# Down weights of the last two tiles scaled on GpSimd into two 16-bit parts, with their products summed in two PSUM banks

**Trace summary.** How to read it: one execution, slowest core, us unless ns; L and a number is a source line. 1 busy time by engine, 2 the same in 40 slices (tenths; PEclk the granted TensorE clock), 3 DMA queues, 4 the chain that set the end, 5 groups by cost and what they waited for, 6 DMA issues and landing times.

```text
span 117.0 us, 2750 instructions; the slowest of 8 cores (115.3 to 117.0 us)
## 1 busy us (share of the span) xinstructions
PE 98.0 (84%) x954; PEld 80.9 (69%) x954; DVE 88.8 (76%) x222; ACT 81.4 (70%) x168; POOL 69.5 (59%) x79
## 2 busy tenths in 40 slices
PE   6940799997899999999969999997999999986500
PEld 6940588896479589678838998885887777664300
DVE  0016999999798965859937786279889999899991
ACT  3001357687556567546999999998889898969740
POOL 7004559999919607117053000899199999999781
PEclk9999555899999999999999999999999999999995
DMA  1999999999999999999600000000000000000004
GB/s 32 195 242 271 296 364 192 223 208 223 187 169 157 159 181 176 187 153 157 131 15 0 6 0 0 0 0 8 0 0 0 0 8 0 0 0 0 8 20 160
DMA packets 6286, 12.07 MB, mean 103 GB/s; under 512 B 256, under 2 KB 2944, under 8 KB 6144
## 3 DMA queue, kind: packets, MB, share of 16 engines
q0 software_dynamic: 2224, 5.51, 30.2%
q1 hardware_dynamic: 3088, 5.24, 15.7%
q10 hardware_dynamic: 960, 1.14, 4.0%
HBM read 16.87 MB, written 0.52 MB: 149 GB/s over the span
## 4 chain that ended last, share of the span: by engine, by line
PE 40%; DVE 22%; ACT 13%; DMA 10%; issue 9%; POOL 2%; ACTq 1%; DVEq 0%; POOLq 0%
PE bank L1108 18%; DMA cols<-columns 10%; PE bank L1016 7%; DVE bn L696 5%; PE bank L1043 5%; ACT y_part L529 4%; PE bank L980 4%; DVE xnT L721 3%; DVE u L762 3%; PE bank L1180 2%; DVE ysum L762 2%; PE bank L1204 2%; DVE g L762 1%; ACT g L529 1%; ACT L544 1%
## 5 line engine op out<-in xcount | busy, mean ns | idle before, releaser
L385 POOL TENSOR_TENSOR ysum<-ysum,y_part 128x1024 f32<-128x1024 f32 (+1 forms) x12 | 25.0, 2084 | 12.0 <-ACT y_part L529 11.0
L1108 PE MATMUL bank<-xnT,gate_up 128*128 128x256 f16 x224 | 30.4, 272 | 2.0 <-ACT y_part L529 0.7
L1108 PEld LDWEIGHTS bank<-xnT,gate_up 128*128 128x128 f16 x224 | 20.8, 97 | 7.0 <-DVE u L762 2.2
L762 DVE SCALAR_TENSOR_TENSOR g<-bank,gate_dq,g 128x256 f32<-128x256 f32 x37 | 17.7, 479 | 9.1 <-PE bank L1108 7.1
L529 ACT ACTIVATE y_part<-bank,down_dq 128x256 f32<-128x256 f32 x42 | 17.2, 484 | 2.2 <-PE bank L1108 2.2
L1108 PE MATMUL bank<-h,down 128*128 128x256 f16 x112 | 16.0, 272 | 2.2 <-DVE ysum L762 0.7
L762 DVE SCALAR_TENSOR_TENSOR u<-bank,up_dq,u 128x256 f32<-128x256 f32 x37 | 17.6, 475 | 0.0
L696 DVE BATCH_NORM_STATS2 bn<-x_rows 128x6 f32<-128x512 f32 x16 | 10.0, 676 | 8.3 <-DMA x_rows<-x 8.3
L980 PE MATMUL bank<-ident,x_rows 128*128 128x128 f32 x64 | 10.4, 311 | 5.9 <-POOL x_rows L326 5.2
L1016 PE MATMUL bank<-xnT,wqkv 128*128 128x256 f16 (+1 forms) x72 | 13.5, 345 | 0.5 <-DVE xnT L721 0.5
L1108 PEld LDWEIGHTS bank<-h,down 128*128 128x128 f16 x112 | 10.3, 97 | 5.1 <-DVE ysum L762 1.7
(11 more groups left out here) (119 smaller groups left out, 184.2 us busy)
## 6 DMA issues: line engine op xcount, KB each, us to landing
x_rows<-x SPq DMA_DIRECT2D x3, 1024.0 KB, 20.5
gate_up<-gate_up_q POOLq DMA_DIRECT2D x1, 2560.0 KB, 33.0
down<-down_q POOLq DMA_DIRECT2D x1, 1792.0 KB, 35.0
x_rows<-x SPq DMA_DIRECT2D x2, 512.0 KB, 9.8
gate_up<-gate_up_q POOLq DMA_DIRECT2D x1, 1024.0 KB, 19.6
wqkv<-wqkv ACTq DMA_DIRECT2D x1, 768.0 KB, 10.3
x_res<-xT SPq DMA_DIRECT2D x1, 512.0 KB, 30.3
wo<-wo SPq DMA_DIRECT2D x1, 256.0 KB, 22.9
```

What stands on the lines that cost most here:

```text
L385: nc.gpsimd.tensor_tensor(ysum[:, js[0]:], ysum[:, js[0]:], y_part[:, tile % Y_RING, js[0]:], ALU.add).then_inc(s["y_added"], 1)
L762: nc.vector.scalar_tensor_tensor(dst, ffn_out(item), scale, dst, ALU.mult, ALU.add).then_inc(s["dve_drained"], 1)
L1108: last = nc.tensor.matmul(ffn_out(item), w, moving, start=(part == 0), stop=(part == 1))
```

**Timings so far.**

| | before |
|---|---|
| time, median of 3 runs | 118.54 us (118.48 to 118.7) |
| the profiled execution: its time | 118.8 us |
| its span on the slowest core | 117.0 us (cores 115.3 to 117.0) |
| busy: PE, DVE, ACT, POOL | 84%, 76%, 70%, 59% |
| last DMA before the tail: `x_res`, issued at 12.1 us | landed 30.3 us later |
| POOL `TENSOR_SCALAR`, 128x512 f32, L326 | x11, mean 784 ns |
| POOL `TENSOR_TENSOR`, 128x256 f32, L399 | mean 726 to 729 ns |
| POOL `h_lo(0)` ends, `add_y(0)` begins | 62.3 us, 73.3 us |

**Task.**

```python
x = L0_attn_x                                   # (1, 2048, 512) f32
xn = layernorm(x)
s = attention(xn, Wqkv, bqkv, Wo, bo)           # one head of width 128, keys: all 2048 rows
Wd[o, i] = down_q[o, i] * down_s[o, i // 128]   # int4 values in [-8, 7], f32 scales; (512, 1792)
# Wg, Wu likewise from gate_q, gate_s and up_q, up_s; (1792, 512)
h = silu(xn @ Wg.T) * (xn @ Wu.T)               # (2048, 1792)
out = x + s * silu(h @ Wd.T)
```

**Modification.** A vector of 1,024 scales (those of tiles 12 and 13) is loaded to all partitions, on the SyncE queue ahead of `x_res`. DVE takes its maximum and makes a power of two from it, POOL multiplies the scales by that power, and later multiplies the integer weights of the two tiles by the scales and splits the result into two 16-bit parts. A down product of these tiles is then three matmuls in place of two. The products of both tiles gather in two PSUM banks, and DVE adds each of the four column blocks to `ysum` once. The order of the last products changes from column pairs to tiles.

```diff
@@ FFN items
     steps.append(down(OT - 4) + down(OT - 3))
-    last = down(OT - 2) + down(OT - 1)
-    last.sort(key=lambda item: item[2] // 2)
-    steps.append(last)
@@ SyncE, between the loads of wo32 and x_res
+            sp.dma_start(down32[:].rearrange("p t h -> p (t h)"), down_rows.partition_broadcast(P)
+                         ).then_inc(s["down_rows_landed"], 16)
@@ GpSimd
+            def fit_down_rows():
+                pool.wait_ge(s["down_rows_landed"], 16)
+                pool.wait_ge(s["down_fit_ready"], 1)
+                nc.gpsimd.tensor_scalar(down32[:], down32[:], fit[:, 4:5], 0.0, ALU.mult, ALU.add
+                                        ).then_inc(s["down_fitted"], 1)
+
+            def make_whole_down():
+                whole = down16[:, WHOLE_FROM:]
+                pool.wait_ge(s["down_landed"], 16)
+                pool.wait_ge(s["down_fitted"], 1)
+                nc.gpsimd.tensor_tensor(down32[:], whole, down32[:], ALU.mult
+                                        ).then_inc(s["down_scaled"], 1)
+                pool.wait_ge(s["down_scaled"], 1)
+                nc.gpsimd.tensor_copy(whole, down32[:]).then_inc(s["down_hi_made"], 1)
+                pool.wait_ge(s["down_hi_made"], 1)
+                nc.gpsimd.tensor_tensor(down_lo[:], down32[:], whole, ALU.subtract
+                                        ).then_inc(s["down_lo_made"], 1)
...
             split_k(2)
+            fit_down_rows()
             split_k(3)
             add_gate_up(0)
             split_k(4)
...
                     h_lo(0)
-
+                    make_whole_down()
@@ ScalarE
             def last_silu(b):
...
-                if b:
-                    act.wait_ge(s["last_h_lo_ready"], b)
-                nc.scalar.activation(silu_of(u_last)[:, b], g32[:, u_last % G_RING, b], ACT.Silu
+                nc.scalar.activation(last_silu_of(b), g32[:, u_last % G_RING, b], ACT.Silu
...
                     last_h_hi(0)
+                    last_silu(1)
                     store_attention(0)
-                    last_silu(1)
...
             for j in range(HT):
-                act.wait_ge(*drained(("y", OT - 1, j)))
+                act.wait_ge(s["y_joined"], j + 1)
@@ VectorE
+            def fit_down():
+                dve.wait_ge(s["down_rows_landed"], 16)
+                chain(nc.vector.reduce_max(down_max[:], down32[:], AX_XY, apply_absolute_value=True))
+                chain(nc.vector.tensor_scalar(bound[:, 4:5], down_max[:], 8.0, None, ALU.mult))
+                powers_of_two(slice(4, 5)).then_inc(s["down_fit_ready"], 1)
+                dve.wait_ge(s["down_fit_ready"], 1)
+                chain(nc.vector.tensor_scalar(unfit[:, 4:5].bitcast(I32), fit[:, 4:5].bitcast(I32), -1.0,
+                                              INVERSE_BITS, ALU.mult, ALU.add))
+                chain(nc.vector.tensor_tensor(y_unscale[:], unfit[:, 4:5], unfit[:, 2:3], ALU.mult))
+
+            def join_y(j):
+                if j < 2:
+                    dve.wait_ge(*drained(("y", WHOLE_FROM - 1, j)))
+                else:
+                    dve.wait_ge(s["y_added"], WHOLE_FROM)
+                dve.wait_ge(s["y_done"], j // 2 + 1)
+                nc.vector.scalar_tensor_tensor(ysum[:, j, :], whole_out(j), y_unscale[:, 0:1], ysum[:, j, :],
+                                               ALU.mult, ALU.add).then_inc(s["y_joined"], 1)
...
             split_v(3)
+            fit_down()
             accumulate_early(6)
...
-                    if u == u_last + 1 and n == 2:
+                    if u == u_last + 1 and n == 1:
                         last_h_lo(1)
...
+            for j in range(HT):
+                join_y(j)
@@ TensorE
+            def whole_down(tile, j):
+                n = tile - WHOLE_FROM
+                if n == 0 and j % 2 == 0:
+                    wait_for_pair(whole_pair(j) - F_RING)
+                if j == 0:
+                    pe.wait_ge(s["last_h_lo_ready"], n + 1)
+                    pe.wait_ge(s["down_lo_made"], 1)
+                out = slice(j * P, (j + 1) * P)
+                hi, lo = down16[:, tile, out], down_lo[:, n, out]
+                for part, (w, a) in enumerate(((hi, 0), (lo, 0), (hi, 1))):
+                    last = nc.tensor.matmul(whole_out(j), w, h16[:, tile // 2 % H_RING, a, n, :],
+                                            start=(n == 0 and j % 2 == 0 and part == 0),
+                                            stop=(n == WHOLE - 1 and j % 2 == 1 and part == 2))
+                if n == WHOLE - 1 and j % 2 == 1:
+                    last.then_inc(s["y_done"], 1)
...
+            for tile in range(WHOLE_FROM, OT):
+                for j in range(HT):
+                    whole_down(tile, j)
```

More of the change, by code:

```diff
@@ L36 @@
 BANK = 512
+WHOLE = 2
+WHOLE_FROM = OT - WHOLE
 GROUPS = ((0, 2), (2, 4), (4, 8), (8, 12), (12, 16))
@@ L121, in drained_by_vector @@
     if kind == "y":
-        return tile >= OT - 2 or (tile > POOL_Y and at < 2)
+        return tile > POOL_Y and at < 2
     return 0 < at < (HT - 1 if tile in POOL_ADDS else HT)
@@ L138, with build @@
 ACT_ITEMS = [i for i in FFN_ITEMS if not drained_by_vector(i)]
-def build(nc, x, xT, wqkv, wo, columns, gate_up_q, down_q, outT):
+def build(nc, x, xT, wqkv, wo, columns, down_rows, gate_up_q, down_q, outT):
     with ExitStack() as ctx:
@@ L174, in build @@
         wo_max = sb("wo_max", [1, 1], F32)
-        bound = sb("bound", [P, 4], F32)
-        fit = sb("fit", [P, 4], F32)
-        unfit = sb("unfit", [P, 4], F32)
+        bound = sb("bound", [P, 5], F32)
+        fit = sb("fit", [P, 5], F32)
+        unfit = sb("unfit", [P, 5], F32)
+        down_max = sb("down_max", [P, 1], F32)
+        y_unscale = sb("y_unscale", [P, 1], F32)
+        down32 = sb("down32", [P, WHOLE, HID], F32)
+        down_lo = sb("down_lo", [P, WHOLE, HID], F16)
         qkv_unscale = sb("qkv_unscale", [P, 1], F32)
@@ L233, in build @@
             sum_inverted o_scaled o_transposed o_hi_ready o_lo_ready
-            attn_product attn_stored last_h_lo_ready dve_small ysum_zeroed ffn_product dve_drained act_drained
+            attn_product attn_stored last_h_lo_ready down_rows_landed down_fit_ready down_fitted down_scaled down_hi_made down_lo_made y_done y_joined dve_small ysum_zeroed ffn_product dve_drained act_drained
             gu_added silu_done h_ready h_hi_ready h_lo_ready y_added final_silu final_scaled
@@ L255, in ffn_out, with whole_pair, whole_out, last_silu_of @@
             return held[:, half * OWN:(half + 1) * OWN]
+        def whole_pair(j):
+            return len(FFN_ITEMS) // 2 + j // 2
+        def whole_out(j):
+            return ffn_ps[(whole_pair(j) - AHEAD) % F_RING][:, (j % 2) * OWN:(j % 2 + 1) * OWN]
         def silu_of(u):
             return silu_ps.rearrange("p (b r) -> p b r", r=OWN) if u else silu32[:]
+        def last_silu_of(b):
+            return silu32[:, b] if b else silu_of(PAIRS - 1)[:, b]
         def last_silu_at(j):
@@ L646, in last_h_hi @@
                 act.wait_ge(*produced(("y", 2 * (u_last - H_RING) + 1, HT - 1)))
-                nc.scalar.activation(h16[:, u_last % H_RING, 0, b], silu_of(u_last)[:, b], ACT.Copy
+                nc.scalar.activation(h16[:, u_last % H_RING, 0, b], last_silu_of(b), ACT.Copy
                                      ).then_inc(s["h_hi_ready"], 1)
@@ L931, in make_last_h @@
                 dve.wait_ge(*drained(("u", 2 * u_last + b, HT - 1)))
-                nc.vector.tensor_tensor(silu_of(u_last)[:, b], silu_of(u_last)[:, b], u32[:, u_last % G_RING, b],
+                nc.vector.tensor_tensor(last_silu_of(b), last_silu_of(b), u32[:, u_last % G_RING, b],
                                         ALU.mult).then_inc(s["h_ready"], 1)
@@ L936, in last_h_lo @@
                 dve.wait_ge(s["h_hi_ready"], u_last + b + 1)
-                nc.vector.tensor_tensor(h16[:, u_last % H_RING, 1, b], silu_of(u_last)[:, b],
+                nc.vector.tensor_tensor(h16[:, u_last % H_RING, 1, b], last_silu_of(b),
                                         h16[:, u_last % H_RING, 0, b], ALU.subtract
@@ L1094, in ffn_product @@
                 if kind == "y":
[L1095 to L1098, removed]
+                    pe.wait_ge(s["h_lo_ready"], tile // 2 + 1)
                     if tile == 0 and at == 0:
@@ L1286 @@
         "wqkv": np.asarray(L0_attn_Wqkv), "wo": np.asarray(L0_attn_Wo), "columns": per_output,
+        "down_rows": np.asarray(L0_ffn_down_s).T[WHOLE_FROM:].reshape(-1),
         "gate_up_q": np.concatenate([grouped(L0_ffn_gate_q), grouped(L0_ffn_up_q)], axis=1),
```

**Effect.** Slower: a run takes 4.1% more time than it did.

| | before | after |
|---|---|---|
| time, median | 118.55 us (118.48 to 118.70, 4 runs) | 123.41 us (123.14 to 123.49, 4 runs) |
| ratio | | 1.0408, 95% interval 1.0389 to 1.0428 |
| the profiled execution: its time, span of the slowest core | 118.8, 117.0 us | 123.49, 121.7 us |

What follows compares the result with a forecast made beforehand. The prediction took DVE to bound the tail's end, and POOL's wait for the fit to delay ACT's first silu and TensorE behind it: 118.54 + 3.2 - 0.8 = 120.9 us, between 119.7 and 122.2.

Steps and rivals of the forecast that it cites:

- That the fit on VectorE would hold GpSimd, and GpSimd the first silu: Middle: GpSimd waits for the power of two ahead of split_k(3), ending at 58.4 to 58.6 us, not 55.25; some 3.2 us.
- the scaling of 1,024 numbers: GpSimd, middle: multiplying 1,024 scales from 51.8 us takes 1.5 us, twice 784 ns.
- The small operations: VectorE's fit, behind the maximum: three chained small operations of about 0.25 us each.
- the forecast's terms: VectorE's fit: start at 49.6 us, maximum about 1.25, three operations about 0.25 each; power of two at about 51.8 us.
- That this delay would go to the end as it is: From ACT's first silu, through the drains that release TensorE: some 3.2 us go straight to the end.
- That the tail would give 0.8 us: Tail: a third join ends near 111.7 us in place of 112.46, a gain of 0.8 us.
- The count of VectorE's work: Tail: two of ten ysum additions stay, four joins come behind the products; about 1.6 us less for DVE.
- the third block: Tail: the third column block's silu started only at 112.48 us, behind ten ysum additions taking 4.17 us.
- That the weights' three operations would fit into GpSimd's idle time: GpSimd: these operations, about 6.5 us, fit into its idle stretch of 11 us before add_y(0).
- The rival of the forecast: ACT and TensorE catch up the late silu within the attention rounds, leaving the tail's gain: 117.8 us; faster given 0.07.

**Why the prediction was right in its direction and wrong in its size.**

The forecast was 120.9 us, between 119.7 and 122.2; the kernel took 123.41 us against 118.55. The main cause of the measured outcome is the place of the scales' preparation in the engines' fixed order: GpSimd stood idle for 11.61 us until VectorE had the power of two, and ScalarE and TensorE came late behind it. With the preparation alone (load, fit, scaling and the weights' three operations) put into the kernel before, at its places in the change, the kernel took 122.86 us, 4.05 us more than before. With all its work kept in the changed kernel, and only the fit and the scaling moved to later places, the stretch up to the first exponential and TensorE's clock in the attention rounds were those of before, and the kernel took 121.05 us against 118.81.

**That the fit on VectorE would hold GpSimd, and GpSimd the first silu: right, and a little less than said.** Forecast was 3.2 us; all eight cores show 2.49 (14.83 against 12.34 us from `split_v(3)` to the first exponential). The largest error of its terms was the scaling of 1,024 numbers: 1.12 us where I had taken twice the time for 512 (1.5). The small operations came right by luck: there are four of them ahead of GpSimd's work and not three, but 0.19 us apart and not 0.25. And the forecast's terms give 51.6 us for the power of two (49.6, 1.25 and three times 0.25), where it went on with 51.8. With the scaling on GpSimd moved away and the fit left, 0.41 us of the 2.49 remained.

**That this delay would go to the end as it is: this step failed.** I carried the silu's delay to the end and did not ask what TensorE does while it waits. Its wait for ScalarE at the start of the attention rounds grew from 0.73 to 1.94 us, and behind it three of eight cores had a granted clock of about 0.5 for some 3.5 us. Their rounds took 19.53 us in place of 17.86, which is 1.67 us on the slowest core. With 30 matmuls on constants in that wait, the clock stayed at 1.00 there on all cores, and all their rounds took 17.85 or 17.86 us. That kernel still took 122.95 us against 118.81 before, by its ratio 0.6% less than the change and not 1.67 us less, as three cores then lost clock in the tail, 1.3 to 1.5 us each. So the loss comes in either place, and whichever core is hit decides. Which core it hits was not settled: all eight waited equally long.

**That the tail would give 0.8 us: wrong, also in sign.** It cost 0.8 us (11.4 us on seven cores against 10.6 to 10.7). The count of VectorE's work was right, four joins in place of eight additions, but two things were left out. The last tile's silu had moved from PSUM to SBUF, so that its multiplication and its low part had both operands in SBUF; beside GpSimd's additions they took 0.79 and 0.92 us in place of 0.42 and 0.41, each ending 0.28 us behind one of these additions, and the bank that TensorE needed next came free later. And with the tiles in turn, no column block was ready early, so GpSimd, which finishes the first two blocks, ended last. I had followed the third block alone, which had been the late one before. With the fit and the scaling moved late, the tail fell from 11.4 to 10.7 us when the silu went back to PSUM, and to 10.6 us when the products had their old order. The Trainium skill ("SBUF — State Buffer", section "SBUF: two separate sides") says that a VectorE operation with two SBUF inputs and a GpSimd operation that reads SBUF exclude each other for a whole instruction, and that the one that starts first goes first. By it the 128x1 product that took 1.46 us, with the fit and the scaling moved late, had to wait for GpSimd's subtraction of 2.13 us; the two ended at 68.31 and 68.30 us, and the trace agrees. One row fits less plainly: in the changed kernel a 128x1 product with two SBUF operands began at 51.45 us, 0.05 us behind the start of GpSimd's scaling, and kept its 0.16 us. Why it did not wait is open.

**That the weights' three operations would fit into GpSimd's idle time: right.** They took 5.4 us (64.51 to 69.95 us), where 6.5 had been forecast, and the attention rounds were not longer for them on the five cores that kept their clock. It was near: with the fit and the scaling moved late, the scaling came ahead of them, and when they ended 7.8 us behind the first exponential in place of 6.5, that one small product of VectorE (the 128x1 product of 1.46 us) fell into the last of them, and the rounds took 0.69 us more. In the change it had begun 0.15 us ahead of the end of that last operation, and kept its 0.16 us.

The sum in spans of the slowest core, core 4 before and core 7 after: 2.49 for the wait, 1.67 for the clock, 0.8 for the tail, less 0.24 because core 7 came to the fit that much earlier, is 4.7 us, and 121.7 less 117.0 is 4.7. The rival of the forecast, that ScalarE and TensorE would catch up within the attention rounds, did not happen on any core: these rounds took 17.85 us or more everywhere.

Not explained: device time less the slowest core's span was 1.8 us before and after, but 1.9 to 2.2 us with the preparation alone in the kernel before, and 1.8 to 2.8 us in the kernels with the fit and the scaling moved late. So the medians of such kernels are less sharp than their stages.

**What to carry to other kernels.**

When a new wait is put into an in-order engine, follow the queue behind it to the engine that will wait in the end, and ask how long that one stands idle: here a delay of 2.5 us, of which TensorE spent 1.94 us idle in one piece, cost another 1.67 us in clock on three of eight cores, and the slowest core is the metric. When an operand moves from PSUM to SBUF on VectorE, look at whether the operation then has two SBUF operands while GpSimd runs, and price it by GpSimd's longest instruction. When partial results are joined at the end, check the block that used to be early as well as the one that used to be late.

**What the runs showed of the hardware that was not expected.**

- Behind a TensorE wait of 1.94 us the granted clock fell to about 0.5 for about 3.5 us on 3 of 8 cores, in each of the two kernels that have it (the change, and the preparation alone). Behind a wait of 1.3 us in the tail, with one of 0.7 us ahead of it, it fell on 0 to 3 of 8 cores, 5 of 32 in four kernels. With tail waits of at most 0.83 us (before, the preparation alone, and the two kernels with a mended tail) it fell on none of 32 cores in that place.
- VectorE products of 128x1 with two SBUF operands took 0.61, 1.46 and 2.01 us in place of 0.16 beside GpSimd, ending within 0.02 us of GpSimd's instruction. One that began 0.05 us behind the start of GpSimd's scaling kept its 0.16 us. The small operations around them, with one tensor operand, stayed at 0.15 us. A product of 128x512 with both operands in SBUF and GpSimd idle took 0.68 or 0.69 us on every core of all eight kernels, no more than with one operand in PSUM.
- Over the 27.35 us from `inv_sum` to the first addition to `ysum`, eight kernels on eight cores each agreed to 0.05 us. Stages cut at fixed instructions gave every cause its size from single profiled runs, where the total times spread by over a microsecond.
